# Projection matmuls between the transposes of the same quarter, in a deformable convolution on TensorE

## The diff under test

In a quarter that has a projection, the order on TensorE was: four transposes, six sampling matmuls, three projection matmuls. It becomes: transpose, projection part, transpose, projection part, transpose, projection part, transpose, six sampling matmuls. The waits of the projection stand ahead of the first transpose. The first eight blocks, ahead of the units, stay as they were in order. No instruction is added or left out, and the other engines' programs are the same.

```diff
-            def project(m):
+            def project_wait(m):
...
+            def project_part(m, part):
+                s, j = divmod(m, NBLK)
+                ky = s % 3
                 r = BR * j + ky - WRAP + (0 if j else H)
                 rows, cols = slice(r, r + BR), slice(ky * 3 * P, (ky + 1) * 3 * P)
-                split_matmul(bank[y_bank(m)][:, 0:3 * P], (xh[:, rows, :], xl[:, rows, :]),
-                             (wch[:, cols], wcl[:, cols])).then_inc(y_done, 1)
-
-            def turn(u, g):
+                x_part, w_part = ((xh, wch), (xh, wcl), (xl, wch))[part]
+                last = nc.tensor.matmul(bank[y_bank(m)][:, 0:3 * P], x_part[:, rows, :], w_part[:, cols],
+                                        start=(part == 0), stop=(part == 2), skip_group_check=True)
+                if part == 2:
+                    last.then_inc(y_done, 1)
+
+            def project(m):
+                project_wait(m)
+                for part in range(3):
+                    project_part(m, part)
+
+            def turn(u, g, ms=()):
...
+                for m in ms:
+                    project_wait(m)
                 for t in range(4):
                     i, hf = divmod((4 * g + t - 1) % (2 * BANDS), 2)
                     last = nc.tensor.transpose(bank[n % 3][:, t * P:(t + 1) * P],
                                                s_p[:, u % 2, i, hf * BR:(hf + 1) * BR, :], ident[:, :])
+                    if t < 3:
+                        for m in ms:
+                            project_part(m, t)
                 last.then_inc(t_done, 1)
...
-                        turn(u, g)
+                        turn(u, g, y_blocks(u, g))
                     if u:
                         sample(u - 1, g)
                     if u == 1 and g == 1:
                         offset_turn(2)
-                    for m in y_blocks(u, g):
-                        project(m)
```

## What the kernel has to compute

```python
off = _conv3x3(x, w_off, b_off).reshape(B, K, 2, H, W)
...
py = hh[None, None] + ky[None, :, None, None] + off_y
px = ww[None, None] + kx[None, :, None, None] + off_x
sampled = _bilinear_gather(x, py, px)
wk = w_conv.reshape(CHO, C, K)
out = jnp.einsum('bckhw,ock->bohw', sampled, wk)
```

## Where the time went without the edit

| what | before |
| --- | --- |
| time, median of 3 | 450.84 us (449.58 to 456.98) |
| the profiled execution | 451.73 us, span 449.9 us |
| TensorE busy | 426.4 us (95%) |
| VectorE busy | 318.1 us (71%) |
| ScalarE busy | 260.5 us (58%) |
| GpSimd busy | 269.1 us (60%) |
| TensorE's share of the chain that ended last | 84% |
| mean granted clock of TensorE | 0.985 |

### One profiled run, no edit

The page is one execution under the profiler, slowest core; times in us unless marked ns, Lnnn a source line. Parts: engine busy times, 40 slices in busy tenths (PEclk is TensorE's granted clock), DMA queues, the critical chain, the costliest instruction groups (busy, mean ns, idle before and its releaser), DMA issues.

```text
span 449.9 us, 7859 instructions
## 1 busy us (share of the span) xinstructions
PE 426.4 (95%) x2820; PEld 367.4 (82%) x2820; DVE 318.1 (71%) x648; ACT 260.5 (58%) x474; POOL 269.1 (60%) x165
## 2 busy tenths in 40 slices
PE   6999999898999999999999968879999999999996
PEld 6774999798999999999999957645677877877774
DVE  4784888779779697787877657675666666666665
ACT  2374576465666666656766547746555555555552
POOL 2463768686768857687675606604456556556553
PEclk9999999899999999999999997899999999999999
DMA  7700000000000000000000050000000000000001
GB/s 253 202 1 1 2 0 1 2 0 2 2 0 1 1 1 2 1 1 0 2 1 1 0 189 0 3 0 1 0 23 1 23 23 0 23 21 2 23 2 47
DMA packets 8230, 9.74 MB, mean 22 GB/s; under 512 B 1517, under 2 KB 5613, under 8 KB 8197
## 3 DMA queue, kind: packets, MB, share of 16 engines
q1 hardware_dynamic: 8196, 9.29, 6.4%
HBM read 7.19 MB, written 2.10 MB: 21 GB/s over the span
## 4 chain that ended last, share of the span: by engine, by line
PE 84%; DVE 5%; issue 4%; ACT 2%; POOL 1%; DMA 1%; SPq 1%; DVEq 0%; POOLq 0%
PE bank L596 22%; PE bank L440 14%; PE bank L573 13%; PE bank L442 13%; PE bank L441 13%; PE bank L484 4%; PE bank L457 2%; DMA xs<-in_x 1%; PE bank L467 1%; PE bank L725 1%; PE bank L527 1%; PE bank L705 1%; DVE conv L881 1%; POOL tl L414 1%; POOL h2l L426 1%
## 5 line engine op out<-in xcount | busy, mean ns | idle before, releaser
L288 POOL TENSOR_TENSOR s_p<-hat 128x2048 f32<-128x2048 f32 x36 | 131.4, 3650 | 70.2 <-PE bank L573 62.9
L426 POOL TENSOR_TENSOR h2l<-h2f,h2h 128x512 fp32r<-128x512 f32 x63 | 81.6, 1295 | 70.5 <-ACT h2h L1301 70.4
L968 DVE TENSOR_TENSOR s_ql<-bank,s_qh 128x512 fp32r<-128x512 f32 x144 | 97.8, 688 | 23.0 <-ACT s_qh L1251 22.8
L1251 ACT CAST s_qh<-bank 128x512 fp32r<-128x512 f32 x144 | 84.5, 588 | 20.9 <-PE bank L573 20.8
L596 PE MATMUL bank<-s_qh,yh 128*128 128x256 f32 x288 | 92.9, 323 | 1.4 <-DVE sums_c L917 1.3
L573 PE MATMUL bank<-ident,s_p 128*128 128x128 f32 x576 | 86.3, 273 | 2.3 <-DVE s_ql L968 2.2
L596 PE MATMUL bank<-s_qh,yl 128*128 128x256 f32 x288 | 81.6, 283 | 0.0
L596 PE MATMUL bank<-s_ql,yh 128*128 128x256 f32 x288 | 81.1, 282 | 0.0
L1199 ACT CAST yh<-bank 128x384 fp32r<-128x384 f32 x96 | 45.9, 479 | 58.7 <-PE bank L442 58.4
L1105 DVE SCALAR_TENSOR_TENSOR h2f<-bank,nrm,wbc 128x512 f32<-128x512 f32 x64 | 47.9, 750 | 41.8 <-PE bank L442 40.4
L942 DVE TENSOR_TENSOR yl<-bank,yh 128x384 fp32r<-128x384 f32 x96 | 53.2, 556 | 33.2 <-ACT yh L1199 32.4
(11 more groups left out here) (150 smaller groups left out, 713.4 us busy)
## 6 DMA issues: line engine op xcount, KB each, us to landing
xs<-in_x SPq DMA_DIRECT2D x8, 256.0 KB, 4.7
xs<-in_x SPq DMA_DIRECT2D x4, 512.0 KB, 3.8
out<-xs SPq DMA_DIRECT2D x7, 256.0 KB, 2.0
wconv_s<-in_w_conv SPq DMA_DIRECT2D x1, 576.0 KB, 5.9
conv<-in_w SPq DMA_DIRECT2D x1, 512.0 KB, 6.9
conv<-in_w2t SPq DMA_DIRECT2D x1, 512.0 KB, 8.2
conv<-in_wo SPq DMA_DIRECT2D x1, 512.0 KB, 8.6
out<-xs SPq DMA_DIRECT2D x2, 128.0 KB, 1.9
```

Of the source, the lines that this page charges most:

```text
L288: return eng.tensor_tensor(s_p[:, u % 2, bands, :, :], h[:, :, 0:WIN].unsqueeze(3).to_broadcast([P, n, WIN, W]), h[:, :, WIN:HAT].unsqueez ...
L426: nc.gpsimd.tensor_tensor(h2l[:, e % 4, :], h2f[:, e % 4, :], f32(h2h[:, e % 4, :]), ALU.subtract).then_inc(h2_done, 1)
L968: nc.vector.tensor_tensor(s_ql[:, u % 2, part], bank[n % 3][:, :], f32(s_qh[:, u % 2, part]), ALU.subtract).then_inc(sq_lo, 1)
L1251: nc.scalar.copy(s_qh[:, u % 2, g * GROUP:(g + 1) * GROUP], bank[(4 * u + g) % 3][:, :]).then_inc(sq_hi, 1)
```

## Measured

Change in run time: +1.8%.

The changed kernel took 461.28 us (median of 10, 457.32 to 464.15), the kernel before in the same comparison 453.08 us (449.58 to 456.98, more runs than stood behind the median above). The ratio is 1.0183, with a 95% interval of 1.0136 to 1.0229: 8 us slower. The forecast was 452.0 us, and its range ended at 456.5 us.

A forecast was written before the change was run, and what follows sets the result against it. The prediction took TensorE to bound the stage: 264 new neighbour pairs at 0 to 0.008 us add 0 to +2 us, and a VectorE collision perhaps one or two us. It forecast 452.0 us, range 448.5 to 456.5 us.

The forecast's parts named there:

- What each neighbour pair costs on TensorE: In quarters with a projection: a transpose before a projection matmul costs 0.11 to 0.12 us, a projection matmul still 0.175 us.
- the sum: Over the kernel's 264 new transpose-to-projection pairs on TensorE: 0 to 0.008 us each, 0 to +2 us in all.
- the way to 436.5 us: On TensorE, transposes behind projection matmuls shed half of 0.11 us: 264 x 0.055 = 14.5 us less; over 2% faster: 0.09.
- The slack of the other engines: Off TensorE: transposes end 0.53 us later, projection 0.6 us or more earlier; copies have over 3 us for about 1.3 us work.
- A collision with VectorE's preparation steps: Off TensorE, the shifted work may collide with VectorE's preparation steps, adding a wait of one or two us.

## Afterwards

### Why the prediction was wrong

**The main cause.** The change slowed the kernel by 1.83% (461.3 us against 453.1 us) mostly because the transposes of a quarter with a projection ended 0.53 us later. Once per unit (one tap of one image) the last transposes release GpSimd's product, the 3.65 us multiplication that builds the matrix `s_p`. One such product moved by 0.58 us, and with it a run of eight VectorE scalings of expert weights that was waiting for its end. The seventh scaling now started 0.04 us behind the start of the next product and took 3.68 us in place of 0.28; VectorE's copies came late, TensorE stood still for 4.34 us, and a stretch at half clock followed (0.52 of full clock in 64 to 71 us). The starts of GpSimd's products mark the cost. The first one behind the gap, in the kernel before and in the changed one:

```profile
66.64 3.65 POOL L288 TENSOR_TENSOR s_p<-hat 128x2048 f32<-128x2048 f32 x1 [2.33 <-PE bank L573]
```
```profile
74.03 3.65 POOL L288 TENSOR_TENSOR s_p<-hat 128x2048 f32<-128x2048 f32 x1 [9.69 <-PE bank L586]
```

The product ahead of the gap started 0.06 us later than in the kernel before (60.16 against 60.10 us), this one 7.39 us later. It is released by a unit with projections, whose transposes end later anyway: the last such product ahead of the gap was 0.58 us late (55.56 against 54.98); the collision cost 7.39 - 0.58 = 6.8 us of the 9.7 us between the two profiled executions. With the scalings moved one unit later the changed kernel took 455.6 us, by its ratio 0.65% above the kernel before, while the same move in the kernel before changed nothing (0.9995). The kernel before with two extra small scalings, TensorE untouched, fell into the same collision and took 457.1 us, 1.1% more.

**What each neighbour pair costs on TensorE: right.** I forecast that a transpose ahead of a projection matmul costs 0.11 to 0.12 us and a projection matmul 0.175 us. The chain shows 0.11 and 0.18, and a quarter of 1.68 us as before. A unit with four such quarters took 6.68 us where it took 6.63: 0.05 us x 22 units = 1.1 us, inside the 0 to 2 us of the sum. With the projection whole and ahead of the transposes, so with no mixed pairs and the same late transposes, the kernel took 462.0 us, 1.95% more than the kernel before; the mixing is thus not where the loss lies.

**That transposes shed half their cost behind a long matmul (the way to 436.5 us): did not happen.** They kept 0.11 us. (The sum gives 450.8 - 14.5 = 436.3 us.)

**The slack of the other engines: the step that failed.** I said that the transposes of a quarter end 0.53 us later, and compared that only with the copies, which had over 3 us. But the last transposes of a unit also release GpSimd's next product. That product is not late for TensorE either; the harm came through VectorE's scalings, which waited for its end and so ran into the next product. TensorE's waits in the kernel before show no trace of it, as TensorE did not wait there. What did show in that kernel's trace were the lines of VectorE and GpSimd: one scaling of 883 ns among seven of 275 (so a scaling inside a product is held), and the eighth beginning 0.28 us ahead of the next product.

**"A collision with VectorE's preparation steps may add a wait of one or two us": right in kind, mis-sized.** It was one wait of 4.3 us with a stretch at half clock, 6.8 us in all. The size could be bounded from rows: a product lasts 3.65 us, and in the kernel before the one wait of 2.2 us already stood ahead of a stretch at 0.68 of full clock:

```profile
85.00:90.00 5.00, 5.00 (x28) 0.68 0.01 3
```

**The rest.** In the profiled executions the loss was 9.7 us. Beside the 6.8 us, the start of the third image cost 1.6 us: its first projection stands ahead of the sampling now, and TensorE waited 0.85 us there for the low part of the image (`xl`) and 0.27 us for `s_ql`, where the kernel before did not wait. 1.7 us went into a second stretch at low clock (0.60 in 204 to 208 us), which followed 2.2 us of matmuls of one and eight columns, not a wait; why it came in this kernel and with the projection whole and ahead, and not in the other kernels, which have the same matmuls, stays open. As it is missing in the changed kernel with the scalings moved too, not all that this kernel gained need be the collision. About 1 us was won back at the start of the second image, where the kernel before had its 2.2 us wait and low clock. With the projection whole and right behind the transposes, whose end is then as early as before, neither the collision nor the stretch of low clock in the convolution came: 449.9 us, 0.5% faster than the kernel before.

### What to carry to other kernels

When an order changes, ask of every semaphore that moves what it releases, also where the released engine has slack: here a GpSimd instruction that shifted by half a microsecond delayed VectorE's work until the next one held it for its whole length. Look for such edges in the trace before: one instruction of a group that took three times its siblings' time, and two engines whose starts lie within some tenths of a microsecond. If work must be put next to transposes whose end releases something, put it behind the signal, not ahead of it: that kernel took 449.9 us here, the others with the projection moved 461.3 and 462.0 us.

### What the runs showed of the hardware

- A VectorE `tensor_scalar` on SBUF (128x128, fp32) that started just behind a GpSimd `tensor_tensor` was held for the whole of it, and the order of the starts decided. A start 0.03 to 0.04 us behind the product gave 3.68 to 3.73 us in place of 0.28 (the longest scaling was 3.68 us in a third kernel too); a start 0.09 us ahead gave 0.28 us. The Trainium skill, "SBUF — State Buffer" ("Who interferes with whom"), has the rule for VectorE's two-port modes: whoever issues first gets the port pair that both share for the whole instruction, and the other blocks. These traces agree where the product was first. Where the scaling was first, the product took 3.69 us in place of 3.65, so a hold of GpSimd shows as 0.04 us at most.
- The subtractions that read PSUM (`s_ql`, 0.69 us each) ran beside the products without being held.
- With a gap of 4.3 us on TensorE the clock of 64 to 71 us was 0.52 in the changed kernel, but 0.76 with the same gap and the projection whole and ahead, and 0.76 with a gap of 3.9 us. A wait of 2.2 us at the second image stood ahead of a stretch at half clock in the kernel before, and of none (1.00 in 83 to 90 us) in that kernel with the scalings moved. So the length of the gap alone does not settle it; what does was not tried. Over its executions the changed kernel took from 457.3 us (mean granted clock 0.985) to 464.2 us (0.967).
